# Setup work as placed stages, other buffers for the feed stage, and the output added by row-indexed transfers

### What does this kernel compute?

```python
mod = (_silu(L0_c) @ L0_wmod).reshape(L0_c.shape[0], 6, 1, -1)
sa, ca, ga, sb, cb, gb = (mod[:, 0], mod[:, 1], mod[:, 2], mod[:, 3], mod[:, 4], mod[:, 5])
ga = (2 * (ga >= 0) - 1) * jnp.maximum(jnp.abs(ga), 0.25)
gb = (2 * (gb >= 0) - 1) * jnp.maximum(jnp.abs(gb), 0.25)
h = _layernorm(x, axis=-1) * (1 + ca) + sa
x = x + ga * _L0_attn_ref(h, Wq, Wk, Wv, Wo)        # rope, causal softmax, 16 heads
h = _layernorm(x, axis=-1) * (1 + cb) + sb
x = x + gb * _L0_ffn_ref(h, gate_w, we_gate, we_up, we_down, ws_gate, ws_up, ws_down)
...
comb = jnp.zeros((N, E), jnp.float32).at[jnp.arange(N)[:, None], topk_idx].add(topk_w)
g = jnp.einsum('nh,eih->nei', x, we_gate)
u = jnp.einsum('nh,eih->nei', x, we_up)
eo = jnp.einsum('nei,ehi->neh', jax.nn.silu(g) * u, we_down)
y = jnp.einsum('neh,ne->nh', eo, comb)
sh = jax.nn.silu(x @ ws_gate.T) * (x @ ws_up.T) @ ws_down.T
```

### Which lines change?

Setup pieces become stages with times of their own in a new table ONCE, run once; the ones rows are put one batch at a time. The rest of x is loaded at the start, `wd` from ScalarE's queue at batch 4, and DVE's two clears of `k_apart` go to POOL. The feed stage's silu, hidden and y values live in `turned` and in `v_ones` in place of the probabilities' buffers, its routing products in `ps_a` for `ps_b`, its down products in `ps_b` for `ps_o`. SyncE writes x of a group to the output once attention has added to it; `final` copies y to a buffer of its own, and POOL adds its 4 tiles of 128 rows to the output by 4 row-indexed accumulating transfers a group, one row of 512 B per partition. The times of all tables are new.

```diff
+ONCE = {
+    "dve": """
+        gate_sizes 4.50""",
+    "pool": """
+        clear_v.2 -22.97, mask_rows -14.72, clear_v.0 11.52, ones_rows 11.86, clear_k.1 26.93,
+        clear_v.1 30.08, clear_v.3 54.54, clear_k.2 61.44, feed_constants 74.92""",
+    "sp": """
+        put_gates -31.50, load_gates 29.38""",
+}
...
     "pe": """
...
-        x2_turn 292.43, logits 301.44, counts 317.37, gu.0 320.60, comb_turn 320.67, gu.1 322.88,
...
+        x2_turn 273.43, logits 282.10, counts 293.60, comb_turn 296.20, gu.0 308.60, gu.1 309.26,
...
+        rstd2 265.48, rexp 295.03, cum 299.66, weigh.2 326.25, weigh.3 327.10, weigh.4 330.45,
+        weigh.5 330.94, weigh.6 332.35, weigh.7 335.92, weigh.8 338.61, weigh.9 339.70, store 356.56""",
...
-    for plan, period, count in ((ATTENTION, ATTENTION_PERIOD, B), (FEED, FEED_PERIOD, G)):
-        for entry in plan[engine].split(","):
+    for plan, period, count in ((ONCE, 0.0, 1), (ATTENTION, ATTENTION_PERIOD, B), (FEED, FEED_PERIOD, G)):
+        for entry in filter(None, plan.get(engine, "").split(",")):
...
-        half = lambda n: probs[n // 2][:, N * (n % 2):N * (n % 2) + N]
-        silu, hid, gy = [half(n) for n in range(2)], [half(2 + n) for n in range(NH)], half(6)
+        row_ids = sb("row_ids", [P, B * NT], mybir.dt.uint32)
+        y_rows = [sb(f"y_rows{n}", [P, T, D]) for n in range(2)]
+
+
+
+        halves = lambda t: [t[:, 0:N], t[:, N:2 * N]]
+        flat_v = [vo[:, :, :, :].rearrange("p t h w -> p (t h w)") for vo in v_ones]
+        silu = halves(turned[:, :, :, :].rearrange("p j o q -> p (j o q)"))
+        hid = halves(flat_v[(B - 4) % NV]) + halves(flat_v[(B - 3) % NV])
+        gy = flat_v[(B - 2) % NV][:, 0:N]
...
+            sp.dma_start(x_all[:, 4 * NT:, :], tiles[:, 4 * NT:, :]).then_inc(x_rest, 16)
+
+            def put_gates(_):
                 sp.wait_ge(gates_computed, 1)
                 sp.dma_start(gate_rows, gate_mag[:, :]).then_inc(gates_written, 16)
+
+            def put_ones(n):
+                sp.wait_ge(ones_made, 1)
+                sp.dma_start(k_apart[n][KS:KM, :, :, :].rearrange("r a g q -> r a (g q)").bitcast(F32),
+                             max_ones.unsqueeze(1).to_broadcast([2 * NG, NA, NG * S])).then_inc(ones_put[n], 16)
+
+            def load_gates(_):
                 sp.wait_ge(gates_written, 16)
                 sp.dma_start(gates[:, :, :].rearrange("p b d -> p (b d)"),
                              gate_rows.rearrange("b d -> (b d)").unsqueeze(0).to_broadcast([P, B * D])
                              ).then_inc(gates_loaded, 16)
-                sp.dma_start(x_all[:, 4 * NT:, :], tiles[:, 4 * NT:, :]).then_inc(x_rest, 16)
-                sp.dma_start(wd_sb[:, :], wd).then_inc(ffn_loaded, 16)
...
-                    put_ones()
-                    load_rest()
+                if b < NQ:
+                    put_ones(b)
...
-            def store(i):
-                sp.wait_ge(out_ready, i + 1)
+                spread_rows(i)
+
+            def spread_rows(i):
+                sp.wait_ge(x1_ready, 2 * i + 2)
                 sp.dma_start(out.rearrange("b (t p) d -> p (b t) d", p=P)[:, T * i:T * i + T, :],
-                             x_all[:, T * i:T * i + T, :]).then_inc(out_stored, 16)
-
-            run("sp", {"put": put, "get_q": get_q, "get_k": get_k, "m_put": m_put,
-                       "comb_put": comb_put, "spread": spread, "store": store})
-            sp.wait_ge(out_stored, 16 * G)
+                             x_all[:, T * i:T * i + T, :]).then_inc(x1_stored, 16)
+
+            run("sp", {"put_gates": put_gates, "load_gates": load_gates, "put": put, "get_q": get_q, "get_k": get_k, "m_put": m_put,
...
+            def mask_rows(_):
+                link(g.memset(mask_q[:, :, :], 0.0))
+                g.affine_select(out=mask_q[:, :, :], in_=mask_q[:, :, :], compare_op=ALU.is_ge, fill=NEG, base=0,
+                                pattern=[[0, NA], [-1, P]], channel_multiplier=1).then_inc(mask_ready, 1)
+
+            def clear_k(_, n):
+                g.memset(k_apart[n][:, :, :, :].bitcast(F32), 0.0).then_inc(k_clear[n], 1)
+
+            def clear_v(_, n):
+                link(g.memset(v_ones[n][:, :, :, :], 0.0))
+                pair = v_ones[n][:, :, :, :].rearrange("p t (c o) w -> p t c o w", o=2)
                 for o in range(2):
                     for t in range(NT):
-                        g.memset(pair[:, t, :, o, 16 * o + DK:16 * o + 2 * DK], 1.0).then_inc(pool_consts, 1)
-
-            def more_constants():
+                        g.memset(pair[:, t, :, o, 16 * o + DK:16 * o + 2 * DK], 1.0).then_inc(v_clear[n], 1)
...
+                g.iota(row_ids[:, :], [[P, B * NT]], base=0, channel_multiplier=1).then_inc(ids_made, 1)
...
+            def store(i):
+
+                pool.wait_ge(out_ready, i + 1)
+                pool.wait_ge(x1_stored, 16 * (i + 1))
+                if i == 0:
+                    pool.wait_ge(ids_made, 1)
+                for t in range(T):
+                    g.indirect_dma_start(out.rearrange("b q d -> (b q) d"),
+                                         bass.IndirectOffsetOnAxis(ap=row_ids[:, T * i + t:T * i + t + 1], axis=0),
+                                         y_rows[i % 2][:, t, :], None, bounds_check=B * S - 1, compute_op=ALU.add
+                                         ).then_inc(out_stored[i % 2], 16)
+
+            run("pool", {"store": store, "mask_rows": mask_rows, "ones_rows": ones_rows, "clear_k": clear_k, "clear_v": clear_v,
+                         "feed_constants": feed_constants, "rstd": rstd_of, "add": add, "lo": lo, "mask": mask, "x1": x1,
                          "rstd2": rstd2_of, "rexp": rexp, "cum": cum, "weigh": weigh}, {("rstd", 0)})
+            for n in range(2):
+                pool.wait_ge(out_stored[n], 16 * T * G // 2)
...
+                elif half == 0 and u == NU - 1:
+                    for n in range(NQ):
+                        act.wait_ge(ones_put[n], 16)
...
+                if part == 0:
+                    s.dma_start(wd_sb[:, :], wd).then_inc(ffn_loaded, 16)
...
-            v.memset(k_apart[1][:, :, :, :].bitcast(F32), 0.0).then_inc(k_clear[1], 1)
+            v.tensor_copy(gate_raw[:, :], ps_o[0:B, P:P + D]).then_inc(mod_stored, 1)
             dve.wait_ge(rope_ready, 1)
 
-            def more_setup():
-                v.memset(k_apart[2][:, :, :, :].bitcast(F32), 0.0).then_inc(k_clear[2], 1)
-                dve.wait_ge(mod_ready, 2)
-                v.tensor_copy(gate_raw[:, :], ps_o[0:B, 0:D]).then_inc(mod_stored, 1)
+            def gate_sizes(_):
                 dve.wait_ge(mod_stored, 2)
                 magnitude(gate_raw[:, :], gate_neg[:, :], gate_sign[:, :], gate_mag[:, :], gates_computed)
-                magnitude(gb_raw[:, :], gb_neg[:, :], gb_sign[:, :], gb[:, :], gates_computed)
-                dve.wait_ge(gates_computed, 2)
+                magnitude(gb_raw[:, :], gb_neg[:, :], gb_sign[:, :], gb[:, :], gb_computed)
...
-                if b == 0 and j == 1:
-                    more_setup()
...
             def final(i):
                 dve.wait_ge(y_turned, i + 1)
-                tiles = x_all[:, T * i:T * i + T, :]
-                v.tensor_tensor(tiles, ps_t[:, :].rearrange("p (t d) -> p t d", t=T), tiles, ALU.add
-                                ).then_inc(out_ready, 1)
-
-            run("dve", {"stats": stats, "norm": norm, "rope": rope_turn, "dmax": row_max, "neg": neg,
+                if i >= 2:
+                    dve.wait_ge(out_stored[i % 2], 16 * T * (i // 2))
+                v.tensor_copy(y_rows[i % 2][:, :, :], ps_t[:, :].rearrange("p (t d) -> p t d", t=T)
+                              ).then_inc(out_ready, 1)
...
+            mm(ps_o[0:B, P:P + D], cT[:, :], wmod_sb[:, 2 * D:3 * D], start=True, stop=True).then_inc(mod_ready, 1)
...
-                mm(ps_o[:, :], wd_sb[:, k * D:k * D + D], hid[(NX * i + k) % NH], start=k == 0,
+                mm(ps_b[:, :], wd_sb[:, k * D:k * D + D], hid[(NX * i + k) % NH], start=k == 0,
```

More of the change, by code:

```diff
@@ L48 @@
[L48 to L51, removed]
+        x_turn 0.00, qk.0 1.84, qk.1 3.52, v 10.84, max.0 32.02, max.1 32.84, max.2 33.99, max.3 34.20,
+        max.4 35.00, max.5 37.89, max.6 38.02, max.7 39.80, max.8 40.82, max.9 41.57, max.10 44.09,
@@ L52 @@
+        max.11 46.72, m_turn 49.51, exp.0 54.80, exp.1 55.38, exp.2 56.14, exp.3 57.47, exp.4 58.70,
+        exp.5 59.59, values.0 59.60, exp.6 62.88, exp.7 62.96, values.1 64.02, exp.8 64.81, exp.9 66.12,
+        values.2 66.95, exp.10 67.52, exp.11 68.14, values.3 69.21, values.4 71.71, values.5 72.52,
+        o_turn 74.58, on_turn 76.42, wo 79.94""",
     "act": """
-        h1 0.00, hi 13.09, v_copy 17.87, m_copy 55.75, aexp.0 66.83, aexp.1 67.05, aexp.2 68.43,
-        aexp.3 69.27, aexp.4 69.52, aexp.5 69.84, aexp.6 70.75, aexp.7 70.95, aexp.8 71.03, aexp.9 71.54,
@@ L55 @@
-        aexp.10 74.14, aexp.11 74.22, o_copy 81.19, on_copy 85.78""",
```

(119 more changed lines are left out.)

7 lines of the change are left out of this document (1 added, 6 removed).

### What did one profiled run look like?

How to read it: one execution, slowest core, us unless ns; L and a number is a source line. 1 busy time by engine, 2 the same in 40 slices (tenths; PEclk the granted TensorE clock), 3 DMA queues, 4 the chain that set the end, 5 groups by cost and what they waited for, 6 DMA issues and landing times.

```text
span 518.8 us, 9081 instructions
## 1 busy us (share of the span) xinstructions
PE 473.9 (91%) x3145; PEld 337.4 (65%) x3145; DVE 345.7 (67%) x788; ACT 223.0 (43%) x432; POOL 305.7 (59%) x355
## 2 busy tenths in 40 slices
PE   4246499999999999999989989999999999999996
PEld 3133367777777677777766767666666676767663
DVE  5966477677877677777666745858585858574632
ACT  1010145656565576656554666333333333333231
POOL 6542235475565575655643384878686867767542
PEclk9768779999999999999987999999999999999999
DMA  3148432223331234322122002140404040505151
GB/s 93 47 85 240 156 106 63 90 66 98 104 112 60 95 113 124 122 66 93 62 100 64 4 4 110 54 164 1 166 0 164 1 183 1 183 3 182 42 184 40
DMA packets 27605, 47.29 MB, mean 91 GB/s; under 512 B 4136, under 2 KB 22600, under 8 KB 26408
## 3 DMA queue, kind: packets, MB, share of 16 engines
q1 hardware_dynamic: 26840, 45.40, 27.0%
q10 hardware_dynamic: 720, 1.31, 0.9%
HBM read 35.16 MB, written 10.63 MB: 88 GB/s over the span
## 4 chain that ended last, share of the span: by engine, by line
PE 84%; DMA 4%; DVE 4%; SPq 3%; issue 2%; POOL 1%; ACT 1%; ACTq 0%; DVEq 0%; POOLq 0%
PE ps_o L1075 13%; PE ps_s L962 12%; PE ps_o L979 10%; PE ps_s L937 9%; PE ps_s L1045 7%; PE ps_s L1047 7%; PE ps_s L1046 7%; PE ps_s L935 6%; DMA qk_rows<-hilo 2%; PE ps_t L1004 1%; DMA gate_rows<-gate_mag 1%; PE ps_t L991 1%; PE ps_b L910 1%; PE ps_b L911 1%; SPq L320 1%
## 5 line engine op out<-in xcount | busy, mean ns | idle before, releaser
L724 DVE TENSOR_REDUCE mx<-ps_s 128x2 f32<-128x512 f32 (+1 forms) x192 | 126.8, 688 | 69.2 <-PE ps_s L937 68.4
L464 POOL TENSOR_SCALAR_AFFINE_SELECT probs<-probs 128x512 f32<-128x512 f32 (+1 forms) x96 | 75.7, 793 | 108.6 <-ACT probs L561 108.5
L561 ACT ACTIVATE probs<-ps_s 128x512 f32<-128x512 f32 x192 | 110.6, 601 | 56.9 <-PE ps_s L962 55.3
L937 PE MATMUL ps_s<-k_apart,q_all 96*128 96x512 f32 x192 | 99.0, 535 | 0.0
L608 ACT ACTIVATE probs<-ps_s 128x512 f32<-128x512 f32 x80 | 47.8, 599 | 117.4 <-PE ps_s L1047 116.8
L508 POOL TENSOR_TENSOR probs<-probs,k_apart 128x512 f32<-128x512 f32 x64 | 83.6, 1332 | 22.0 <-DVE probs L855 13.7
L962 PE MATMUL ps_s<-q_all,k_apart 104*128 104x128 f32 (+1 forms) x512 | 92.4, 289 | 1.8 <-DMA q_all<-mT 1.5
L855 DVE TENSOR_TENSOR probs<-probs,ps_s 128x512 f32<-128x512 f32 x80 | 54.1, 685 | 59.7 <-PE ps_s L1047 40.4
L962 PEld LDWEIGHTS ps_s<-q_all,k_apart 104*128 104x128 f32 x512 | 81.8, 195 | 16.9 <-issue 6.6
L1045 PE MATMUL ps_s<-h_hi,wgu_hi 128*128 128x512 f32 x160 | 81.0, 506 | 0.0
L1075 PE MATMUL ps_o<-probs,wd_sb 128*128 128x512 f32 x160 | 79.2, 596 | 0.3 <-POOL probs L508 0.3
(11 more groups left out here) (140 smaller groups left out, 599.5 us busy)
## 6 DMA issues: line engine op xcount, KB each, us to landing
k_apart<-comb_rows SPq DMA_DIRECT2D x8, 2048.0 KB, 7.4
qk_rows<-hilo SPq DMA_DIRECT2D x16, 512.0 KB, 2.6
q_all<-qk_rows SPq DMA_DIRECT2D x48, 128.0 KB, 2.9
k_apart<-qk_rows SPq DMA_DIRECT2D x192, 32.0 KB
out<-x_all SPq DMA_DIRECT2D x8, 256.0 KB, 8.0
gates<-gate_rows SPq DMA_DIRECT2D x1, 1024.0 KB, 4.9
q_all<-mT SPq DMA_DIRECT2D x64, 8.0 KB
xn<-in_wgu ACTq DMA_DIRECT2D x3, 256.0 KB, 2.8
```

What stands on the lines that cost most here:

```text
L464: g.affine_select(out=v, in_=v, compare_op=ALU.is_ge, fill=0.0, base=0, pattern=[[0, NA if u < NG else 2 * NA], [1, P]], channel_multiplie ...
L561: s.activation(probs[u][:, 512 * half:512 * half + 512], ps_s[2 + r % 2][:, :], ACT.Exp, scale=SCALE).then_inc(exp_done, 1)
L724: v.reduce_max(mx[:, 1 if heads == 2 else 0, NG * a + head:NG * a + head + heads], ps_s[r % 2][:, :].rearrange("p (g q) -> p g q", g=heads ...
L937: mm(view[:, :, :], q_all[b % NQ][0:KS, a, P * t:P * t + P], k_apart[b % NQ][0:KS, a, head:head + heads, 0:keys], start=False, stop=True, ...
```

### How long did it take before?

| | before |
|---|---|
| median of 3 runs | 518.24 us |
| the profiled execution's own time | 520.49 us |
| its span in the trace | 518.8 us |
| granted PE clock, mean share of full speed | 0.956 |
| PE busy | 473.9 us (91%) |
| DVE busy | 345.7 us (67%) |
| POOL busy | 305.7 us (59%) |
| ACT busy | 223.0 us (43%) |

### What was predicted before the run?

PE was taken as nearly full from 78 us on, so an earlier start moves all later work forward. 518.2 - 14 (start) + 2 (feed) + 4 (end) = 510, said as 509 us, range 497 to 520 in 8 cases of 10.

### Faster or slower?

Change in run time: +12.8%.

| | before | after |
|---|---|---|
| median | 520.0 us (516.1 to 524.72, 4 runs) | 584.82 us (584.21 to 586.1, 4 runs) |
| ratio, with its 95% interval | | 1.1278 [1.1197, 1.1359] |
| span in the trace | 518.8 us | 584.4 us |
| granted PE clock | 0.956 | 0.913 |
| PE busy | 473.9 us | 500.3 us |

A forecast was written before the change was run, and what follows sets the result against it.

The forecast's parts named there:

- 14 us gained at the start: Start: round trip's wait, two large loads and clears leave the path, so scores begin near 30 us; 14 us off.
- 2 lost in the feed stage: Feed stage on POOL: four row-indexed transfers per group add 2 us over all groups.
- 4 at the end: End: four issues from POOL replace the last store, issued at 516.06 us, and end about 4 us later.
- most is absorbed: I add 2 us over all groups: Feed stage: transfers stand between two weighings where POOL idles 1.62 us, with more idle following; 2 us remain.
- 1 us of POOL per transfer: Feed stage: each row-indexed transfer estimated to take 1 us of POOL, four per group.
- The rival named: Feed stage: 3 us per transfer makes POOL the limit at 29 us per group; about 545 us; slower by over 2%: 0.10.

### Why was the prediction wrong?

Forecast were 509 us (497 to 520) and 0.10 for slower by over 2%; the kernel takes 584.82 us against 520.0. The forecast was the sum of 14 us gained at the start, 2 lost in the feed stage and 4 at the end. (It comes to 510.2, and was taken as 509.)

- **The cause of the loss** is the new output on POOL. With the setup stages, homes and orders of the change kept and the output alone put back (DVE adds x, SyncE stores), the kernel took 510.46 us, 74.4 less than the change. POOL takes its stages in a fixed order: it waits for DVE's final copy of a group and then issues four row-indexed accumulating transfers, ahead of the next group's last three weighings of hidden values, for which PE's down products (the second product of each expert) wait. That closes a loop from one group's copy to the next one's, and all that POOL spends in it lengthens every group: 33.81 us against 24.56.
- **The failed step: "most is absorbed: I add 2 us over all groups".** It set the transfers against POOL's idle time in the group, of which it read 1.62 us between two weighings. Those stand ahead of the last of eight weighings; the transfers stand ahead of the sixth, where POOL had not paused. And idle time of an engine that works in order and feeds another within the group is no reserve at a place where others wait for what stands behind. One plain transfer there, which holds POOL 1.44 us, made a group 1.64 us longer than the wait alone did, and the kernel 16.4 us slower (532.16 against 515.72). Four row-indexed ones made the group 8.43 us longer and the kernel 69.1 us slower. Some of the 16.4 may come from the early write of x, which the wait-only kernel also lacks; no run had that write without transfers.
- **The mis-sized term: 1 us of POOL per transfer.** No row stood behind it. Measured is one every 1.85 us, and POOL is held (its next work comes later by) 7.23 us a group for four, 1.81 each. Exchanged for four plain accumulating transfers (3.67 us) the kernel took 551.49 us, and for a single plain one (1.44 us) 532.16. The Trainium skill, "DMA: Bandwidth & Descriptors", section "SWDGE vs HWDGE vs iDMA", says that a transfer issued from GpSimd has its descriptors computed in software by a GpSimd core, and that accumulating is only to be had there. The traces agree that such a transfer takes time of POOL, 0.92 to 1.81 us for 128 rows.
- **The wait was not seen.** The new tables put POOL's store at 356.56 and DVE's final copy, on which it waits, at 368.57, so POOL reaches it first in every group and idles, 33.4 us in eight waits. Alone it costs little: with the wait kept and no transfer the kernel took 515.72 us. Moving the four transfers behind the next group's weighings, where the copy is ready, took the wait away and gave 556.85 us, 28.0 less than the change. There they delayed the routing (the choice of experts), and PE waited up to 4.8 us at a time for its counts, so the 28.0 us are not the price of the wait alone.
- **Overlooked with it: the copy comes late.** In the group read, PE has turned y at 439.58 us and DVE copies it at 454.10, since the copy stands in DVE's order behind the routing of a later group, whose logits PE makes from 452.78 on. These 14.5 us are part of the loop. Whether the loss would go with an earlier copy wasn't tried.
- **The clock was left out.** In the group from 421.80 to 455.60 us PE stands 4.4 us waiting for a weighing, and from 430.40 to 437.80 it then works at a granted clock of 0.50 (1.2 GHz). It is idle for 4.9 us of this group and busy for 28.90, where before the same products took 24.60 and PE never stood. Between the first and the last expert product it is idle 35.6 us more and busy 23.5 us more than before, which makes the 59.1 us that this stretch has grown.
- **The rival named, POOL over its limit at 29 us of work a group with 545 us, had the right engine and not the mechanism.** In the group of 33.80 us read POOL is busy 24.02, and at most 41.15 of 52 us in the stretches read, so it never fills up. Its place in a loop sets the time, not its total.
- **The end**: 4 us forecast; from the start of DVE's last copy of y to the end of the span it takes 13.5 us (570.89 to 584.4), against 3.5 from DVE's last addition before (515.34 to 518.8), so 10.0 more. The last of the four issues begins at 577.95 us. The whole stretch behind the last expert's gate product grew by 19.8 us, and its other 9.8 fall ahead of that last copy: there the last group's weighings stand behind the previous group's transfers, and PE waits 7.6 us for one of them, which the forecast's sum for the end had left out.
- **The start was right in kind, and not all of its 14 us reached the end**: the first expert product comes 13.3 us earlier (303.1 against 316.4), the first scores 10.7, batch 1's rows 17.3. With the old output the product comes 11.8 us earlier, and at the end 7.7 us of the span are left (9.6 of the medians), since from the first to the last expert product that kernel takes 4.2 us more than before. In its trace the granted clock is 0.84 from 295 to 315 us, where before it was 1.00, and two of its groups take 25.7 us; which part of the change does this wasn't tried. Nor did a run take the start's pieces apart, so which of the moved loads and clears gives the gain is argued from the traces alone.

### What carries over to other kernels?

A transfer issued from a compute engine is an instruction in that engine's order: before moving it there, ask what stands behind it and who waits for that, and not how much idle time the engine has. Look for a loop: if the engine's next work feeds what the transfer waits for in the next round, each microsecond of it is paid in every round, here a little over one for one, what the lower clock costs included. Look also at what else lengthens the loop: here 14.5 of 33.8 us pass between the y that is ready and the copy that stands late in DVE's order. If such a transfer must be, make it one plain instruction: 512 rows in one cost 1.44 us of POOL, in four 3.67, in four with row indices 7.23.

### What did the runs show of the hardware?

- The record of a plain accumulating transfer on POOL lasts nearly the same for 512 rows as for 128: medians of 1.37 and 1.35 us. What follows starts before the record ends, so the hold is read from the next instructions: 1.44 us for one of 512 rows, 3.67 for four of 128 in a row, 0.92 each.
- A row-indexed transfer of 128 rows has a record of 1.55 us (median), and the next one starts 1.85 us after its start; four hold POOL 7.23 us, twice the plain ones. Both forms landed in a median of 3.2 us from issue, the one of 512 rows in 6.4.
- In a group in which PE had stood for 4.4 us (425.96 to 430.37) the granted clock read 0.50 from 430.40 to 437.80 us, though PE was busy for 6.90 of these 7.40 us.
